# Attention scores from the rows of four heads only, with spread keys shared by the banks

## What was changed

`key_blocks` now has room for four heads' spread instead of sixteen: each partition's keys are copied four times, and the copy of a head is zero outside the rows of every fourth head. A bank's matmul then reads only the rows of its own four heads: rows 32j to 32j+31 of queries and spread keys for 16 heads, rows 64j to 64j+63 for 8 heads. All banks of an attention are claimed first and the matmuls issued after one another; for the masked attention the mask's matmuls follow, each on its bank's 32 rows too, for which the mask operands fill 128 partitions, with the three parts of the fill value in the first rows of each group of 32 and zeros in the others. The estimated times of the scheduler are altered for `scores` and `blocks`, and the scheduler lets a score step start only when all its banks are free, so the order of all work is made anew.

```diff
@@ engine_times @@
     if kind == "scores":
         if what.quads == 4:
-            return ("pe", 0, 3.4), ("dve", 1.1, 4.7), ("act", 2.2, 3.4)
-        return ("pe", 0, 1.7), ("dve", 1.05, 2.4), ("act", 2.2, 1.1)
+            return ("pe", 0, 1.0), ("dve", 1.15, 5.3), ("act", 2.9, 3.7)
+        return ("pe", 0, 0.9), ("dve", 1.05, 2.7), ("act", 2.2, 1.2)
     if kind == "blocks":
-        return ("pool", 0, 3.4 if what.quads == 4 else 1.8),
+        return ("pool", 0, 1.3),
@@ schedule, times @@
                 for k in range(banks):
-                    at = max(at, released[len(released) - RING + k] - k * t / banks)
+                    at = max(at, released[len(released) - RING + k] - (0 if kind == "scores" else k * t / banks))
@@ tiles @@
-        key_off = sb("key_off", [3, SLOTS, CTX], BF16)
-        fill_h = sb("fill_h", [3, P], BF16)
-        key_blocks = sb("key_blocks", [P, 2, 16, P])
+        key_off = sb("key_off", [P, SLOTS, CTX], BF16)
+        fill_h = sb("fill_h", [P, P], BF16)
+        key_blocks = sb("key_blocks", [P, 2, 4, P])
@@ TensorE, scores @@
-                        for j in range(a.quads):
-                            job = (kind, n, s, j)
-                            b = claim(job)
-                            pe.wait_ge(blocks_ready, o + 1)
-                            to = b[:, 0:4 * a.keys]
-                            ins = mm(to, queries_T(s), key_blocks[:, o % 2, 4 * j:4 * j + 4, 0:a.keys],
-                                     stop=(a is not CROSS0))
-                            if a is CROSS0:
-
-                                pe.wait_ge(mask_ready, 1)
-                                ins = mm(to, fill_h[:], key_off[:, s, :].unsqueeze(1).to_broadcast([3, 4, CTX]),
-                                         start=False)
-                            filled(ins, job)
+                        jobs = [(kind, n, s, j) for j in range(a.quads)]
+                        banks = [claim(job) for job in jobs]
+                        pe.wait_ge(blocks_ready, o + 1)
+                        if a is CROSS0:
+                            pe.wait_ge(mask_ready, 1)
+                        width = P // a.quads
+                        for j, job in enumerate(jobs):
+                            of = slice(width * j, width * j + width)
+                            ins = mm(banks[j][:, 0:4 * a.keys], queries_T(s)[of, :],
+                                     key_blocks[of, o % 2, :, 0:a.keys], stop=(a is not CROSS0))
+                            if a is not CROSS0:
+                                filled(ins, job)
+                        if a is CROSS0:
+                            for j, job in enumerate(jobs):
+                                of = slice(width * j, width * j + width)
+                                filled(mm(banks[j][:, 0:4 * a.keys], fill_h[of, :],
+                                          key_off[of, s, :].unsqueeze(1).to_broadcast([width, 4, CTX]), start=False),
+                                       job)
@@ GpSimd, mask and blocks @@
-                pool.tensor_scalar(key_off[:], mask_u8[0:3], -1.0, None, ALU.add).then_inc(mask_ready, 1)
+                pool.tensor_scalar(key_off[:], mask_u8[:], -1.0, None, ALU.add).then_inc(mask_ready, 1)
...
-                        shape = [P, a.heads, a.keys]
-                        pool.tensor_tensor(key_blocks[:, o % 2, 0:a.heads, 0:a.keys],
+                        shape = [P, 4, a.keys]
+                        pool.tensor_tensor(key_blocks[:, o % 2, :, 0:a.keys],
                                            keys_T(s)[:, 0:a.keys].unsqueeze(1).to_broadcast(shape),
-                                           const(f"heads{a.heads}").unsqueeze(2).to_broadcast(shape),
+                                           const(f"quad{a.heads}").unsqueeze(2).to_broadcast(shape),
                                            ALU.mult).then_inc(blocks_ready, 1)
@@ constants made on the host @@
-        heads16=p[:, None] // CROSS0.dh == np.arange(16)[None, :],
-        heads8=p[:, None] // CROSS1.dh == np.arange(8)[None, :], fill=parts)
+        quad16=p[:, None] // CROSS0.dh % 4 == np.arange(4)[None, :],
+        quad8=p[:, None] // CROSS1.dh % 4 == np.arange(4)[None, :], fill=parts)
```

More of the change, by code:

```diff
@@ L103 @@
 SHAPE_COLS = 0
-for _name, _n in (("ident", 128), ("tri", 128), ("onehot", 32), ("iota", 8), ("heads16", 16), ("heads8", 8), ("fill", 1)):
+for _name, _n in (("ident", 128), ("tri", 128), ("onehot", 32), ("iota", 8), ("quad16", 4), ("quad8", 4), ("fill", 1)):
     SHAPE[_name] = (SHAPE_COLS, _n)
@@ L1157, in _ @@
                                       ALU.mult)
-            dve.tensor_copy(fill_h[:], shape_c[0:3, SHAPE["fill"][0]:SHAPE["fill"][0] + 1].to_broadcast([3, P]))
+            dve.tensor_copy(fill_h[:], const("fill").to_broadcast([P, P]))
             dve.tensor_scalar(colset("e1"), colset("e1"), 0.5, None, ALU.mult)
@@ L1450, in _host_layout @@
     for i in range(3):
-        parts[i] = (np.array([rest], f).view(np.uint32) & np.uint32(0xFFFF0000)).view(f)
+        parts[i::32] = (np.array([rest], f).view(np.uint32) & np.uint32(0xFFFF0000)).view(f)
         rest = f(rest - parts[i, 0])
```

## The program it belongs to

```python
# cross attention of layer 0: 16 heads, 120 keys, with a mask
score = jnp.einsum('bhqd,bhkd->bhqk', qh, kh) / np.sqrt(HEAD_DIM).astype(np.float32)
score = jnp.where(kv_mask[:, None, None, :], score, jnp.float32(-10000.0))
attn = jax.nn.softmax(score, axis=-1)
...
# self attention of layer 1: 16 heads, 128 keys; the causal mask comes after the softmax
scores = jnp.einsum('bqhd,bkhd->bhqk', Q, K) / math.sqrt(HEAD_DIM)
alpha = jax.nn.softmax(scores, axis=-1)
...
# cross attention of layer 1 (120 keys) and six cells (128 keys): 8 heads
scores = jnp.einsum('bqhd,bkhd->bhqk', qh, kh) / jnp.sqrt(jnp.asarray(dh, q.dtype))
```

## Where the time went without the edit

| | |
|---|---|
| median of 3 runs | 10048.78 us (10047.44 to 10054.38) |
| the profiled execution, its span | 10033.0 us |
| TensorE busy (matmul) | 8031.5 us, 80% |
| VectorE busy | 6661.1 us, 66% |
| ScalarE busy | 4671.5 us, 47% |
| GpSimd busy | 4194.1 us, 42% |
| mean granted TensorE clock | 0.850 |
| DMA | 39.02 MB, mean 4 GB/s |

### Profiler output for the unedited kernel

One profiled execution on the slowest core, in us unless ns is written; L12 is line 12 of the kernel. 1 busy time (PEld: TensorE's weight loads), 2 busy tenths in 40 slices (PEclk: granted clock), 3 DMA queues, 4 the chain that ended last, 5 costly groups with the idle time before them and its releaser, 6 DMA issues. The chain is left out here.

```text
span 10033.0 us, 148800 instructions
## 1 busy us (share of the span) xinstructions
PE 8031.5 (80%) x52176; PEld 6454.5 (64%) x52176; DVE 6661.1 (66%) x17818; ACT 4671.5 (47%) x11152; POOL 4194.1 (42%) x4246
## 2 busy tenths in 40 slices
PE   6778877888777887778877788777887778877788
PEld 5666756667566675666756667566675666756667
DVE  7666676666766667666676666766667666676666
ACT  4363453634436344363443635436344363443634
POOL 4444344443444434444344443444434444344443
PEclk8888978889788897888978889788897888978889
DMA  1000000000000000000000000000000000000000
GB/s 49 3 3 2 2 3 3 3 2 2 4 2 3 2 2 4 2 3 2 2 4 2 3 2 2 4 2 3 2 2 4 2 3 2 3 3 2 3 1 2
DMA packets 20045, 39.02 MB, mean 4 GB/s; under 512 B 3513, under 2 KB 14145, under 8 KB 18497
## 3 DMA queue, kind: packets, MB, share of 16 engines
q1 hardware_dynamic: 19264, 28.85, 0.9%
HBM read 24.65 MB, written 4.19 MB: 3 GB/s over the span
## 5 line engine op out<-in xcount | busy, mean ns | idle before, releaser
L1121 POOL TENSOR_TENSOR key_blocks<-big,shape_c 128x1024 f32<-128x1024 f32 (+3 forms) x576 | 1291.7, 2243 | 1895.5 <-ACT head_values L1024 1617.8
L1215 DVE SCALAR_TENSOR_TENSOR big<-bank,cols,big 128x127 f32<-128x127 f32 (+2 forms) x6144 | 1604.6, 340 | 441.6 <-ACT big L971 438.1
L1305 DVE TENSOR_REDUCE top_score<-bank 128x4 f32<-128x512 f32 (+1 forms) x1408 | 948.8, 680 | 1027.2 <-PE bank L692 1017.6
L692 PE MATMUL bank<-key_blocks,big 128*128 128x512 f32 (+1 forms) x2816 | 1480.6, 649 | 8.8 <-POOL key_blocks L1121 7.5
L1131 POOL TENSOR_TENSOR tanh_v<-tanh_v,big 128x512 f32<-128x512 f32 x768 | 976.5, 1271 | 1051.0 <-ACT tanh_v L982 747.2
L692 PEld LDWEIGHTS acc<-head_values,big 128*128 128x128 f32 (+1 forms) x11264 | 1359.7, 198 | 29.2 <-issue 16.0
L692 PE MATMUL acc<-head_values,big 128*128 128x64 f32 (+10 forms) x11264 | 1362.4, 277 | 9.1 <-DVE big L1316 5.6
L1031 ACT ACTIVATE big<-big 128x512 f32<-128x512 f32 (+1 forms) x1408 | 848.3, 622 | 509.4 <-DVE big L1297 507.8
L1099 POOL TENSOR_SCALAR rstd<-mv 128x1 f32<-128x1 f32 x640 | 150.5, 235 | 2116.0 <-DVE mv L1180 2110.3
L692 PE MATMUL bank<-x_in_T,in_w 128*128 128x128 f32 x4352 | 786.4, 341 | 292.6 <-DVE big L1215 228.1
L1132 POOL TENSOR_TENSOR big<-tanh_v,big 128x512 f32<-128x512 f32 x768 | 976.2, 1271 | 60.2
(11 more groups left out here) (151 smaller groups left out, 13606.8 us busy)
## 6 DMA issues: line engine op xcount, KB each, us to landing
x_in_T<-in_x_T SPq DMA_DIRECT2D x16, 256.0 KB, 2.8
x_N<-in_x SPq DMA_DIRECT2D x16, 256.0 KB, 3.5
out_x<-y SPq DMA_DIRECT2D x16, 256.0 KB, 2.3
ctx_T<-in_ctx_T SPq DMA_DIRECT2D x16, 240.0 KB, 2.4
in_w<-in_w_in SPq DMA_DIRECT2D x1, 2320.0 KB
up_w<-in_up SPq DMA_DIRECT2D x1, 2048.0 KB
misc_w<-in_misc SPq DMA_DIRECT2D x1, 1476.0 KB
edge_w<-in_edge SPq DMA_DIRECT2D x1, 1280.0 KB
```

The lines of the kernel that those rows point to most:

```text
L692: return pe.matmul(o, lhsT, rhs, start=start, stop=stop, skip_group_check=True)
L1121: pool.tensor_tensor(key_blocks[:, o % 2, 0:a.heads, 0:a.keys], keys_T(s)[:, 0:a.keys].unsqueeze(1).to_broadcast(shape), const(f"heads{a.h ...
L1215: ins = dve.scalar_tensor_tensor(out=v[:, t, back:], in0=b[:, t * P:(t + 1) * P - back], scalar=col("taps", TAPS * ch + TAPS - 1 - back), ...
L1305: dve.tensor_reduce(top_score[:, s, 4 * j:4 * j + 4], banks[j], AX, ALU.max).then_inc(dve_step, 1)
```

## On the chip

Run time stayed within half a per cent, up by 0.39%.

The changed kernel takes 10084.69 us (median, 10072.06 to 10086.82) against 10048.11 us: 1.0039 times as long, 95% interval 1.0024 to 1.0053. It is slower by 0.4%; 9600 us, faster by 4.5%, was forecast.

The account below looks back on a forecast made before the run. The prediction took TensorE alone to set the pace in the cells, the last 147 us of a trip. Savings less 3 us summed to about 28 us a trip, 450 us in 16: 9600 us expected, range 9470 to 9790.

Parts of the forecast that it names:

- 3 us a trip: Whole kernel: deduction for an attention taking up to four of six banks before its first product and for remade work order.
- the ratio from the half-row products: Score products: existing 64-row products take 72 ns a record against 130 ns for 128 rows, ratio 0.55.
- about 1.4 us for four products: Sixteen-head attentions: four products on separate quarters fall from 4.4 us to about 1.4, 12 us for four slots, half counted.
- The strongest rival in the prediction: Score products: no overlap, cells win nothing, 128 wide attentions each wait about 1.4 us longer; about 10,230 us; slower given 0.04.
- 20 us a trip from the cells: Cells' 24 eight-head attentions: two products fall from 1.88 to about 1.03 us, 0.85 us less each, 20 us a trip.
- The earlier stages: Attentions before the cells: half of 12 us for sixteen heads, perhaps 4 us for causal ones, 10 us a trip.

## Looking back

### Why the prediction was wrong

**The main cause.** The prediction summed what the narrow products save and took off 3 us a trip for all that the new order of the work and the claiming of banks might cost. The order alone costs 400 us, 25 us in each of 16 trips: with the same narrow products, the same claims and the same GpSimd work, but the scheduler's old inputs and so the old order, the kernel takes 9685 us, inside the forecast range of 9470 to 9790, and with the new order 10085. The kernel of before with nothing but the new order takes 10599 us instead of 10045. The gain of the products was real, 361 us in the old order, and the order ate it and a little more. This term, 3 us a trip without any row behind it where 25 were measured, is the step that failed.

**Do products on separate rows overlap?** Yes. The prediction took the ratio from the half-row products that the kernel already had, 0.55, and expected 1.03 us for a cell's two products; they take 1.13 instead of 1.88. For sixteen heads it expected about 1.4 us for four products. In the masked attention they take 1.18 us (median of 64); in the causal one the shortest group is 1.14 us, against a shortest of 3.60 before, and the four start within about 20 ns. The Trainium skill, "TensorE: Matmul & The Clock Gate", section "Measured speedup vs the span model", gives a measured speedup of 3.07 for four products of 512 columns on 32 rows each; this trace is close to it, with 3.60 / 1.14 = 3.2. Only 3 of the 64 causal groups are that short, at a granted clock of 1.00; the other 61 take about 2.09 us at 0.50 to 0.52, the lower of TensorE's two levels (1.2 GHz). The strongest rival in the prediction, that they would not overlap, was the wrong rival: the kernel got slower by the term that the prediction had priced at 3 us a trip.

**Is a cell's saving worth its full time because TensorE is saturated there?** No. The prediction counted 20 us a trip from the cells since TensorE was busy 97% of them. With the old order their period went from 6.08 to 5.82 us only, 6 us a trip. The score products had hidden ScalarE's copy of the next slot's node products; when they shrank, the step behind them started 0.66 us earlier, and 0.24 of that went into waiting for this copy (0.16 more went in TensorE's own steps around). A saturated engine's saving counts only as far as the next wait that it hid.

**The earlier stages** were counted with 10 us, and with the old order they give 15. So two sizes were off in opposite ways, which helped the sum: 361 us measured in the old order, where about 500 stood in the prediction before its deduction.

**Is it the clock?** The mean granted clock fell from 0.850 to 0.811, and unchanged products got longer: the value products of all attentions were busy 1362.4 us before and 1509.4 after. But with narrow products in the old order the clock is 0.821, those products take 1417.8 us, and the kernel is 3.6% faster than before. In the wide kernel with the new order it is 0.841, and that kernel is the slowest of all. All kernels with narrow products had 0.800 to 0.827, those with wide ones 0.841 to 0.851: the clock takes back part of what is saved, but does not sort the kernels. Nor is it the main part of what the order costs. From the old order to the new, both with narrow products, TensorE's idle time grows by 277 us (2036 to 2313 in the profiles) and its busy time, in which a lower clock would show, by 113 us (7644 to 7757).

**Where the new order loses.** In both parts of a trip. Up to the cells: the fourth slot starts its first attention's scores 70 us later into a trip (284.9 against 214.7, medians of 15 trips with narrow products in both orders), behind other slots' experts (the new order puts twelve of their first expert steps ahead of it on TensorE, the old one none), and its first cell 16 us later. In the cells: slots come in pairs instead of evenly spaced, TensorE waits for VectorE's node update for up to 2 us, and what is left of a trip is about 8 us longer (a trip takes 627.4 us instead of 604.0). How much of the loss each of these waits makes was not parted further. With the new order in the cells alone the kernel takes 9842 us, with the new order before the cells alone 9859, with both 10085. Of the scheduler's two edits, the new times alone give 10286 us and the new bank rule alone 9958. The greedy choice has fixed weights; every new input that was tried gave a worse order than the old. That these weights had come to fit the old times is likely but not shown: no weights were changed in a run. Nor was the claiming of all banks run by itself. But it is in the 9685 us too, and the wide kernel, which claims one bank at a time, loses 553 us in the new order without it; so it is not needed for the loss. What it costs is not known.

### What to carry to other kernels

Where a program makes the order of the work from estimated times, a change of those estimates is a second change, and often the larger one: measure the new instructions in the old order, and the new order with the old instructions, before either is judged. A term like "the order is made anew" is no small deduction; here orders of the same instructions lie between 9685 and 10286 us. And when a saturated engine gets faster, count its gain only up to the next wait: here two products got 0.75 us shorter and the cells' period only 0.26, and 0.24 went into a wait for ScalarE's copy.

### What was not expected of the hardware

Four products on separate quarters of the rows start within about 20 ns of one another although each is two records and they are issued one product after the other: in the trace the first records of all four come first (at 0, 7, 13 and 20 ns in the shortest group of the causal attention), and the second ones, each of which signals that its bank is filled, from 504 ns on. So the two halves of a float32 product do not keep the next product waiting when that one uses other rows. GpSimd's spreading of 512 columns took 1.04 us against 1.90 for 1024: its time goes with the columns, and a fixed cost would be about 2 x 1.04 - 1.90 = 0.18 us, an estimate from these two.
